# The order of the last step in a linear attention block on one core: transposes, one tile of out projection, and two stores

### What is the reference?

```python
xn = layer_norm(x, norm_g, norm_b)
q, k, v = ((xn @ W + bias).reshape(B, T, H, dh) for W, bias in ((Wq, bq), (Wk, bk), (Wv, bv)))
q = softmax(q, axis=-1)                      # over the 16 features of a head
k = softmax(k, axis=1)                       # over the tokens
ctx = einsum('bnhd,bnhl->bhdl', k, v)
y = einsum('bnhd,bhdl->bnhl', q, ctx).reshape(B, T, D)
scale, shift = split(silu(emb) @ emb_W + emb_b, 2, axis=-1)
h = layer_norm(y, sn_g, sn_b) * (1.0 + scale) + shift
h = silu(h) @ out_W + out_b
return x + gate_msa * h
```

### Which lines change?

On TensorE the transposes of k's exponentials for the last batch go ahead of those of q, and ScalarE's two evictions change places with them. The first of the two tiles of batch 2's out projection moves ahead of the last attention; the first tile of batch 5's moves between the two transposes of the last batch. SyncE's queue stores batch 5 ahead of batch 4, each still behind the wait for its own sum. No instruction that computes is added or taken away.

```diff
@@ -196,7 +196,7 @@
             sp.dma_start(gate_bc[:, :, :].rearrange("p b d -> p (b d)"),
                          cond.rearrange("b d -> (b d)").partition_broadcast(P)).then_inc(gate_in, 16)
             sp.dma_start(outb_bc[:, :], out_b.partition_broadcast(P)).then_inc(gate_in, 16)
-            for b in range(L):
+            for b in (0, 1, 2, 3, L - 2, L - 3, L - 1):
                 if b < L - 2:
                     sp.wait_ge(res_done, b + 1)
                 else:
@@ -475,13 +475,15 @@
             transpose_q(L - 1)
             project_q(L)
             project_v(L)
+            transpose_ek(L)
             transpose_q(L)
-            transpose_ek(L)
             attend(L - 1)
             context(L)
             transpose_y(L - 2)
+            pe.wait_ge(q_sh_done, B)
+            project_out(L - 5, (0,))
             attend(L)
-            project_out(L - 5)
+            project_out(L - 5, (1,))
             pe.wait_ge(ctx_bd_done, B)
             project_out(L - 4)
             transpose_y(L - 1)
@@ -489,9 +491,10 @@
             project_out(L - 3)
             pe.wait_ge(eq_done, B)
             transpose_y_last(0)
+            pe.wait_ge(ek_tok_done, B)
+            project_out(L - 2, (0,))
             transpose_y_last(1)
-            pe.wait_ge(ek_tok_done, B)
-            project_out(L - 2)
+            project_out(L - 2, (1,))
             pe.wait_ge(o_g_done, L - 3)
             project_out(L - 1)
             project_out_last(0)
@@ -902,8 +905,8 @@
             exp_q(L - 1)
             exp_k(L)
             copy_v(L)
+            copy_ek(L)
             exp_q(L)
-            copy_ek(L)
             mask_rec(L)
             act.wait_ge(wg_f_done, 3)
             nc.scalar.activation(w_hi[L - 2][:, :, :], wg_f[L - 2][:, :, :], ACT.Identity).then_inc(wg_hi_done, 1)
```

### What does the profiler show before the change?

The page is one execution under the profiler, slowest core; times in us unless marked ns, Lnnn a source line. Parts: engine busy times, 40 slices in busy tenths (PEclk is TensorE's granted clock), DMA queues, the critical chain, the costliest instruction groups (busy, mean ns, idle before and its releaser), DMA issues.

```text
span 90.1 us, 2073 instructions
## 1 busy us (share of the span) xinstructions
PE 85.0 (94%) x690; PEld 82.5 (91%) x690; DVE 69.5 (77%) x176; ACT 56.4 (63%) x156; POOL 64.5 (72%) x107
## 2 busy tenths in 40 slices
PE   5979999999999999999999999999999999999950
PEld 5957799999999999999999999999999988999940
DVE  0467889679997599899979969496959728999860
ACT  1405337928636979979897694938492679619500
POOL 6450084396999999899989989399939965687900
PEclk9999999999999999999999999999999999999998
DMA  2999997000000000000000000003000300000576
GB/s 42 317 354 358 362 422 305 0 7 0 0 4 0 11 0 4 0 0 0 0 7 0 0 0 0 0 0 116 7 0 0 116 4 4 7 0 0 198 287 213
DMA packets 4188, 7.09 MB, mean 79 GB/s; under 512 B 465, under 2 KB 1873, under 8 KB 4050
## 3 DMA queue, kind: packets, MB, share of 16 engines
q1 hardware_dynamic: 3744, 6.69, 20.6%
q10 hardware_dynamic: 434, 0.28, 1.0%
HBM read 4.87 MB, written 2.10 MB: 77 GB/s over the span
## 4 chain that ended last, share of the span: by engine, by line
PE 87%; DVE 5%; DMA 3%; POOL 1%; issue 1%; POOLq 0%
PE ps_y L382 9%; PE ps_y L369 7%; PE ps_v L299 6%; PE ps_v L303 6%; PE ps_v L301 6%; PE ps_q L303 5%; PE ps_q L299 5%; PE ps_q L301 5%; PE ps_x L351 4%; PE ps_x L238 4%; PE ps_t L339 4%; PE ps_k L289 4%; PE ps_k L292 4%; PE ps_k L290 4%; DMA x_all<-in_x 3%; PE ps_s L395 3%
## 5 line engine op out<-in xcount | busy, mean ns | idle before, releaser
L928 POOL TENSOR_TENSOR rstd<-ve,minus_half 128x2 f32<-128x2 f32 x8 | 5.6, 696 | 8.4 <-ACT nm L780 8.2
L976 POOL TENSOR_TENSOR x_all<-x_all,gob 128x512 f32<-128x512 f32 x8 | 10.3, 1282 | 0.6
L938 POOL TENSOR_SCALAR xhat<-x_all,rstd,nmr 128x256 f32<-128x256 f32 x14 | 8.4, 612 | 2.1 <-PE ps_x L238 1.9
L382 PE MATMUL ps_y<-ctx_bd,eq 128*128 128x136 f32 x64 | 8.8, 280 | 0.1
L505 DVE BATCH_NORM_STATS2 st<-x_all 128x6 f32<-128x256 f32 x16 | 5.9, 412 | 3.6 <-DMA x_all<-in_x 3.6
L517 DVE SCALAR_TENSOR_TENSOR xt_lo<-ps_x,xt_hi 128x512 fp32r<-128x512 f32 x8 | 5.5, 692 | 3.7 <-ACT xt_hi L750 3.7
L382 PEld LDWEIGHTS ps_y<-ctx_bd,eq 128*128 128x128 f32 x64 | 8.0, 190 | 0.3 <-issue 0.3
L965 POOL TENSOR_SCALAR yhat<-y,rstd,nmr 128x256 f32<-128x256 f32 x14 | 7.7, 556 | 0.7
L289 PE MATMUL ps_k<-xt_hi,wk_hi 128*128 128x256 f32 x28 | 7.9, 304 | 0.0
L544 DVE TENSOR_REDUCE qmax<-ps_q 128x32 f32<-128x512 f32 x8 | 5.4, 675 | 3.2 <-PE ps_q L303 3.2
L763 ACT ACTIVATE ek<-ps_k,nkmax 128x256 f32<-128x256 f32 x16 | 7.4, 478 | 0.6 <-DVE nkmax L534 0.6
(11 more groups left out here) (181 smaller groups left out, 286.8 us busy)
## 6 DMA issues: line engine op xcount, KB each, us to landing
out<-x_all SPq DMA_DIRECT2D x7, 256.0 KB, 2.0
x_all<-in_x SPq DMA_DIRECT2D x1, 1024.0 KB, 8.0
gate_bc<-in_cond SPq DMA_DIRECT2D x1, 1024.0 KB, 9.8
x_all<-in_x SPq DMA_DIRECT2D x2, 256.0 KB, 3.3
emb_sb<-in_emb_W SPq DMA_DIRECT2D x1, 512.0 KB, 4.7
x_all<-in_x SPq DMA_DIRECT2D x1, 512.0 KB, 5.7
wk_raw<-in_Wk SPq DMA_DIRECT2D x1, 256.0 KB, 3.0
wv_raw<-in_Wv SPq DMA_DIRECT2D x1, 256.0 KB, 3.5
```

What stands on the lines that cost most here:

```text
L382: ins = mm(ps_y[:, t, h * HC * W:(h + 1) * HC * W], eq[:, b % 2, h, t * P:(t + 1) * P], ctx_bd[:, h, :, :], start=True, stop=True)
L938: ins = nc.gpsimd.tensor_scalar(xhat[:, t, :], x_all[:, b, t, :], rstd1[:, b, t:t + 1], nmr1[:, b, t:t + 1], ALU.mult, ALU.add)
L976: nc.gpsimd.tensor_tensor(x_all[:, b, :, :], x_all[:, b, :, :], gob[:, :].unsqueeze(1).to_broadcast([P, T, D]), ALU.add).then_inc(xres_don ...
```

### What were the times without the change?

| | |
|---|---|
| time, median of 3 runs | 92.13 us (91.97 to 92.44) |
| profiled execution, its own time | 91.86 us |
| its span | 90.1 us |
| granted TensorE clock, mean | 0.996 |
| busy: PE, DVE, POOL, ACT | 94%, 77%, 72%, 63% of the span |
| chain that ended last, by engine | PE 87%, DVE 5%, DMA 3%, POOL 1%, issue 1% |
| last matmul starts in the timeline at | 86.49 us (a group of two) |
| last sum of VectorE (L652) | 86.92 to 87.34 us |
| stores of SyncE's queue | 7 of 256 KB, 2.0 us from issue to landing (median), 4.4 at most |

### What happened to the run time?

New time over old: 0.9929, so faster.

The changed kernel takes 91.39 us (median of 6 runs, 91.27 to 91.49), against 92.03 us for the kernel before, timed beside it (6 runs). The ratio is 0.9929, with a 95% interval of 0.991 to 0.9948: 0.64 us or 0.7% less time.

What follows compares the result with a forecast made beforehand. TensorE was taken to bound the last step until its last out projection tile, then the stores the end; TensorE's and the stores' gains don't add, so 92.13 - 0.37 = 91.76 us, range 91.4 to 92.2.

Steps and rivals of the forecast that it cites:

- the end is set by the DMA engines: Stores at the end: batch 5's sum, ready at 84.84 us, was stored behind batch 4's, ready at 85.51.
- two pauses of TensorE: TensorE's waits of 0.31 us for q_sh ahead of q's transposes and 0.34 us for ctx_bd ahead of the last attention.
- a new wait on yhat: TensorE ahead of batch 6's yhat transposes: about 0.25 us of its gain becomes waiting, leaving 0.3 us.
- the second pause: TensorE's 0.34 us wait for ctx_bd ahead of the last attention, to be filled by a 0.71 us tile of batch 2.
- the tile of batch 2: 0.71 us out projection work on TensorE, claimed to hold the last attention back about 0.1 us beyond its old start.
- the hole: Almost empty DMA stretch, 85.8 to 86.4 us, ahead of the last stores; filling it was claimed worth some 0.5 us.
- the deduction: 0.1 us taken off the DMA gain because batch 3's store would start later, leaving 0.35 to 0.4 us.
- the start of the sum: The time of the kernel before, 92.13 us, from which the forecast subtracted its gain of 0.37 us.
- The way to the slower side: Held-back last attention delays VectorE and residual sums 0.3 us or more; burst ends at 92.3 us; slower by over 0.5%: 0.10.

### Why the prediction had the right cause and too small a gain

The main cause of the 0.64 us is the order of two stores. With the store of batch 5 put ahead of batch 4's and nothing else changed, the kernel took 91.38 us against 92.01; the whole change took 91.39. The order of TensorE and ScalarE alone took 91.83 us, which can't be told from no change (ratio 0.9982, 0.9962 to 1.0002).

- Predicted: the end is set by the DMA engines, which stand idle while batch 5's finished sum waits in SyncE's queue behind batch 4's. Right. In the trace before, the engines were almost empty from 85.8 to 86.4 us and then full to 89.2; after, they were full from 85.2 to 88.8. Batch 5's sum was done at 84.84 us, and its store was issued at 85.92, behind batch 4's at 85.54; after, it was issued at 84.97. With batch 4's store left out of the changed kernel the time fell by another 0.36 us. The Trainium skill, "DMA: Bandwidth & Descriptors", section "Anatomy of one DMA — SWDGE (gpsimd) path", says that a wait on a semaphore is made by the issuing sequencer before it dispatches, and that the DMA engines only consume what is queued. The section describes GpSimd's path; on SyncE's queue the trace agrees: the wait for batch 4's sum, which ended at 85.51 us, held back a store whose data were there at 84.84.
- Predicted: two pauses of TensorE of 0.31 and 0.34 us close, a new wait on yhat takes 0.25 us back, and 0.3 us remain. Right in kind: both pauses are gone, weight loads wait 0.48 us for yhat (the matmuls behind them 0.28 us), and the last matmuls start 0.40 us earlier once the traces are aligned. For the second pause, put down to the context (ctx_bd), the trace before names no releaser; ctx_bd ended at 76.08 us, just ahead of the weight load at 76.15, and with the tile put back behind the attention the trace names ctx_bd for a wait of 0.23 us. Right too that this doesn't add to the stores' gain: with the 0.40 us and without them the time is 91.39 and 91.38 us.
- Predicted: the tile of batch 2, taken as 0.71 us long, holds the last attention back by 0.1 us past its old start, so VectorE's last chain, GpSimd's sums and with them batch 3's store start 0.1 us later, which is taken off the gain. This step failed. Aligned, the last attention starts where it did (76.18 us), VectorE's chain 0.09 us earlier and the sums 0.08 us earlier. TensorE came to the transposes just ahead of the tile 0.42 us earlier (75.03 us aligned, against 75.45), not 0.31 us. From these transposes to the attention it had been 0.73 us, and to the tile it is now 0.36, so another 0.37 us was free; the tile took 0.79 us, which is the sum of the two. The 0.71 us had been read from rows of batch 3's out projection (ps_k, 78.61 to 79.32); batch 2's first tile took 0.80 us before the change too (77.10 to 77.90). Before the change VectorE shows no wait for the attention: its first operation behind it, at 76.94 us, follows batch 6's statistics (76.78) without a pause. The statistics now come 0.33 us earlier (76.45 aligned), and the operation, now with 0.15 us idle ahead of it, 0.09 us earlier. The tile does hold the chain back, but against an order without it: put behind the attention again, with the rest of the change kept, VectorE and GpSimd came 0.22 to 0.24 us earlier and the kernel took 91.10 us.
- Predicted: the hole is worth some 0.5 us, so 0.35 to 0.4 us after the deduction, taken as 0.37. The gain was 0.64 us. The stores' order alone measured 0.63 us (0.46 to 0.89 by the interval), 0.56 us by the end of the burst in its trace, so the hole was taken 0.06 to 0.13 us short, which the interval doesn't tell from nothing. The rest of the change took nothing off: 0.64 us against 0.63 by the times, 0.62 against 0.56 by the traces, where 0.1 us had been deducted.
- The forecast of 91.76 us missed the measured 91.39 us by 0.37 us. Of these 0.27 us are the gain, and 0.10 us the start of the sum: it was counted from 92.13 us, the median of 3 runs, and beside the changed kernel the kernel before took 92.03 us. The measured time lies just under the lower end of the range, 91.4.
- The way to the slower side, later residual sums and a later burst, didn't come about.

The chain of waits gave TensorE 87% of the span both before and after, and the largest term of the sum was still in none of its links: the chain ended with the last matmul and VectorE's last sum, and left out the queue of bytes behind them.

### What carries over to other kernels?

Where the last stores of a kernel run as one full burst, the end is the start of the burst plus its bytes, and a faster compute engine is worth only what it moves of that start (here TensorE's end 0.40 us earlier, without the stores' order, gave 0.18 us, which can't be told from nothing); read the DMA row in slices of 0.2 us for an empty stretch ahead of a full one. A queue that stores in the order of the batches stands still for the slowest of them, so issue in the order in which the data are ready. When a pause is filled with work, ask whose chain waits behind that work: here a tile moved into a pause cost 0.29 us of the time (91.39 us, and 91.10 with the tile put back), because VectorE and GpSimd, which feed the stores, waited for what came after it, while TensorE ended at the same time either way.

### What did the runs show of the hardware?

- The unbroken burst of the changed kernel moved 1.31 MB (the slices from 85.2 us on, five stores' worth of 256 KB) in 3.6 us, 364 GB/s. The Trainium skill, "DMA: Bandwidth & Descriptors", section "Where 436 GB/s comes from", puts the memory's side at about 358 GB/s for one core. The burst as a whole lies within 2% of that, and single slices lie above it (up to 399), so it is no ceiling for a slice of 0.2 us.
- The rate fell at the end of the burst: 358 to 399 GB/s in the slices from 85.4 to 88.0 us, and 312 to 343 in those from 88.0 to 88.8, where ScalarE's queue sends the last two tiles (286 of the 303 packets from 88 to 89 us are its own). The queue rows of the DMA view, 83 to 91 us after the change (packets, MB, share of 16 engines):

```profile
q1 hardware_dynamic: 720, 1.31, 44.3%
q10 hardware_dynamic: 288, 0.26, 9.9%
```

SyncE's queue moved 1.31 MB in 720 packets, ScalarE's 0.26 MB in 288, so about half as much in a packet. That the size of a packet is the cause of the lower rate wasn't tried, and the fall isn't as clear in every trace: with only the order of TensorE and ScalarE changed, ScalarE's packets fell into two stretches, and the slices that were mainly theirs (87.6 to 88.0 and 88.8 to 89.0 us) moved 328, 364 and 353 GB/s.
- From the last busy slice to the end of the span another 0.84 to 0.94 us pass in all six traces (before: 90.1 - 89.24; changed: 89.7 - 88.8), whatever the kernel did ahead of it.
- The place of the same work in the trace shifts by up to 0.33 us between kernels whose code is the same up to there (the q transposes of batch 6 at 68.99 to 69.32 us in the six traces), so differences of some tenths need an aligned comparison.
